# Graph network with four residual layers: basis products begun in the first unit, four PSUM places there, and other moves

### What is the reference?

```python
def rgcn_gate_layer(x, row, col, edge_type, basis, att, gate_w, root, bias):
    w = jnp.einsum('rb,bio->rio', att, basis)          # 2 from 30 matrices of 512 x 512
    ...
    return agg + x @ root + bias

x = _layernorm(x + gcn(x) + x)      # batch_norm, gelu and the identity inside
x = _layernorm(x + sage(x))
x = _layernorm(x + rgcn(x))
x = _layernorm(x + mlp(x))
```

### Which lines change?

Basis products go in quarters, and 23 of 120 quarters now stand in unit 0; so the input is loaded a second time, into `xr`, for the join. Unit 0's dense tiles use four PSUM places and six transposed buffers. Its aggregation runs in column chunks of 512, 512 and 256, each evicted and measured by itself. Groups of the first mix end with a window. The first weights are loaded after the first group, and their maximum is taken later. The last unit's bias is added to the stored residual in unit 4, so that the last unit's tile takes one addition less; its load is issued earlier.

```diff
-PARTS = 5
+PARTS = 3
...
+        GROUP_BLOCKS = [6, 6, 6, 6, 5, 5, 6]
+        SHARES = [(i + 1) * PAIRS // n - i * PAIRS // n for n in GROUP_BLOCKS for i in range(n)]
...
-            return (w + 1) * rest // NWIN - w * rest // NWIN
+            return SHARES[w]
...
-            ("agg", 4, 1): [("bias", 6)],
+            ("dense", 4, 9): [("bias", 6)],
...
-        HALVES = {
-            ("dense", 1): [0, 0, 0, 0, 1, 1, 1, 1, 1, 1],
-            ("agg", 1): [1, 1, 1, 1, 0, 1, 0, 1, 0, 1],
-            ("dense", 2): [1, 1, 1, 1, 1, 2, 1, 1, 2, 1],
-            ("dense", 3): [2] * NT,
-            ("agg", 3): [3, 3, 3, 3, 3, 0, 0, 0, 0, 0],
+        QUARTERS = {
+            ("dense", 0): [0, 0, 1, 0, 1, 1, 1, 0, 1, 1],
+            ("agg", 0): [6, 4, 4, 3, 0],
+            ("dense", 1): [0, 0, 0, 0, 2, 2, 2, 2, 2, 2],
+            ("agg", 1): [2, 2, 1, 1, 1, 2, 1, 2, 1, 1],
+            ("dense", 2): [1, 1, 2, 2, 2, 2, 2, 2, 2, 2],
+            ("dense", 3): [3, 4, 3, 4, 3, 4, 3, 4, 3, 4],
+            ("agg", 3): [4, 4, 4, 4, 2, 0, 0, 0, 0, 0],
...
-        HT_RING = {0: ["w1a", "w1b", "a", "b"], 2: ["a", "b", "fara", "farb"], 3: ["a", "b", "wsta", "wstb"],
+        HT_RING = {0: ["w1a", "w1b", "mida", "midb", "a", "b"], 2: ["a", "b", "fara", "farb"], 3: ["a", "b", "wsta", "wstb"],
...
+        def dense_bank(u, t, m):
+            if u == 0:
+                return (Dp[:, 0, 0, :], Dp[:, 1, 0, :], T[:, 0, :], T[:, 1, :])[t % 4]
+            return Dp[:, t % 2, m, :]
...
-                        wait(pe, s_zlo[u], t - 1)
+                        wait(pe, s_zlo[u], t - 3 if u == 0 else t - 1)
...
-                    if unit["own"] is not None:
+                    if u == NU - 1:
+                        wait(pe, s_v, NT * LN.index(u) + t - 1)
+                    elif unit["own"] is not None:
...
-                    wait(pe, b_ev, b - 1)
-                    for k in range(NT):
...
+                    for i in range(PARTS):
+                        c, w = i * D, min(D, NP - i * D)
+                        wait(pe, b_ev, PARTS * (b - 2) + i + 1)
+                        for k in range(NT):
...
+                        last.then_inc(s_agg[0], 1)
...
+            def load_input(t):
+                if t > 1:
+                    act.wait_ge(s_v, t - 1)
+                else:
+                    act.wait_ge(x_hi, NT)
+                rows = min(P, N - t * P)
+                act.dma_start(xr[0:rows, t % 2, :], x[t * P:t * P + rows, :]).then_inc(e_again[t % 2], 16)
...
+            mixed_out(0)
             load_weights(0, 0)
-            mixed_out(0)
...
+                    if u == 4:
+                        act.wait_ge(s_rb, t + 1)
+                    act.dma_start(xres[ds(t * P, P), :], (w2 if u == 4 else w1)[:, j, :]).then_inc(s_xst[u][j], 16)
...
                         deviation(t, t % 2)
+                        if t < NT - 2:
+                            load_input(t + 2)
...
-            weight_work("counts", 0, 0)
             windows_to(6)
...
+            weight_work("counts", 0, 0)
             windows_to(13)
...
+                        if u == 4:
+                            dve.wait_ge(s_bias[6], 16)
+                            dve.wait_ge(s_r, NT * u + t + 1)
+                            v.tensor_tensor(w2[:, j, :], w1[:, j, :], bias_of(6), ALU.add).then_inc(s_rb, 1)
...
-                    v.scalar_tensor_tensor(acc[:, 0, j, :], Dp[:, j, 0, :], ownc[:, u:u + 1], bias_of(u),
-                                           ALU.mult, ALU.add).then_inc(s_own[u], 1)
-                    dve.wait_ge(s_own[u], t + 1)
...
-                    v.tensor_tensor(w2[:, j, :], acc[:, 0, j, :], xr[:, j, :], ALU.add).then_inc(s_v, 1)
+                    else:
+                        dve.wait_ge(s_r, NT * u + t - 1)
+                    v.scalar_tensor_tensor(w2[:, j, :], Dp[:, j, 0, :], ownc[:, u:u + 1], xr[:, j, :],
+                                           ALU.mult, ALU.add).then_inc(s_v, 1)
...
+                    dve.wait_ge(e_again[j], 16 * (t // 2 + 1))
+                    v.scalar_tensor_tensor(w2[:, j, :], xr[:, j, :], 2.0, Dp[:, j, 2, :], ALU.mult, ALU.add).then_inc(s_v, 1)
...
+                    weight_work("agg", 0, 0)
                     for b in range(KT):
                         block_stats(b)
+                        weight_work("agg", 0, b + 1)
```

More of the change, by code:

```diff
@@ L200, in resnorm_gnn_kernel @@
         LN = [u for u in range(NU) if UNITS[u]["ln"]]
-        e_src, e_dst, e_typ, e_row, e_x = (sem(n) for n in ("e_src", "e_dst", "e_typ", "e_row", "e_x"))
+        e_edge, e_row, e_x = (sem(n) for n in ("e_edge", "e_row", "e_x"))
         s_pad = sem("s_pad")
@@ L242, in resnorm_gnn_kernel @@
         s_wlo = sem("s_wlo")
-        s_hT = {n: sem(f"s_hT_{n}") for n in ("a", "b", "w1a", "w1b", "fara", "farb", "wsta", "wstb", "stga", "stgb")}
+        s_hT = {n: sem(f"s_hT_{n}") for n in ("a", "b", "w1a", "w1b", "mida", "midb", "fara", "farb", "wsta", "wstb", "stga", "stgb")}
         s_d = sem("s_d")
@@ L248, in resnorm_gnn_kernel @@
         s_zlp = {u: sem(f"s_zlp{u}") for u in (3, 4)}
-        s_own = {u: sem(f"s_own{u}") for u in (1, 2, 3, 4, 6)}
+        s_own = {u: sem(f"s_own{u}") for u in (1, 2, 3, 4)}
         s_agg = {u: sem(f"s_agg{u}") for u in range(6)}
@@ L259, in resnorm_gnn_kernel @@
         s_gl = sem("s_gl")
+        s_rb = sem("s_rb")
         s_diag = sem("s_diag")
@@ L267, in resnorm_gnn_kernel @@
         x_sc, x_hi = sem("x_sc"), sem("x_hi")
+        e_again = [sem(f"e_again{j}") for j in range(2)]
         ds = bass.ds
@@ L286, in resnorm_gnn_kernel @@
         DG = Dp[:, 1, 2, 0:2 * NT]
+        GROUP_BLOCKS = [6, 6, 6, 6, 5, 5, 6]
+        assert sum(GROUP_BLOCKS) == NWIN and len(GROUP_BLOCKS) == GROUPS - 1
+        SHARES = [(i + 1) * PAIRS // n - i * PAIRS // n for n in GROUP_BLOCKS for i in range(n)]
         def mix_share(w):
-            rest = PAIRS * (GROUPS - 1)
-            return (w + 1) * rest // NWIN - w * rest // NWIN
+            return SHARES[w]
         def groups_done(w):
-            rest = PAIRS * (GROUPS - 1)
-            return 1 + (w + 1) * rest // NWIN // PAIRS
+            return 1 + sum(SHARES[:w + 1]) // PAIRS
         def mats_of(u):
@@ L370, in loaded @@
             return 16 * at[-1 if last else 0]
-        HALVES = {
-            ("dense", 1): [0, 0, 0, 0, 1, 1, 1, 1, 1, 1],
-            ("agg", 1): [1, 1, 1, 1, 0, 1, 0, 1, 0, 1],
-            ("dense", 2): [1, 1, 1, 1, 1, 2, 1, 1, 2, 1],
-            ("dense", 3): [2] * NT,
-            ("agg", 3): [3, 3, 3, 3, 3, 0, 0, 0, 0, 0],
+        QUARTERS = {
[6 more added lines that the diff above has]
+            ("agg", 3): [4, 4, 4, 4, 2, 0, 0, 0, 0, 0],
         }
-        assert sum(sum(n) for n in HALVES.values()) == 2 * BASES
+        assert sum(sum(n) for n in QUARTERS.values()) == KT * BASES
         SUM_BANK = [(0, 2), (1, 2), (0, 0), (0, 1), (1, 0), (1, 1), (0, 2), (1, 0), (1, 1), (1, 2)]
@@ L399, in resnorm_gnn_kernel @@
         far = Zraw[:, 4 * NT * D - 4 * D:]
-        HT_SLOT = {"a": hT[:, 0], "b": hT[:, 1], "fara": halves_view(far[:, 0:2 * D]), "farb": halves_view(far[:, 2 * D:])}
+        mid = Zraw[:, 3 * NT * D:3 * NT * D + 4 * D]
+        HT_SLOT = {"mida": halves_view(mid[:, 0:2 * D]), "midb": halves_view(mid[:, 2 * D:]), "a": hT[:, 0], "b": hT[:, 1], "fara": halves_view(far[:, 0:2 * D]), "farb": halves_view(far[:, 2 * D:])}
         for n, buffer in (("w1", w1), ("wst", wst), ("stg", stage)):
@@ L403, in resnorm_gnn_kernel @@
                 HT_SLOT[n + side] = halves_view(buffer[:, i, :].bitcast(f16))
-        HT_RING = {0: ["w1a", "w1b", "a", "b"], 2: ["a", "b", "fara", "farb"], 3: ["a", "b", "wsta", "wstb"],
+        HT_RING = {0: ["w1a", "w1b", "mida", "midb", "a", "b"], 2: ["a", "b", "fara", "farb"], 3: ["a", "b", "wsta", "wstb"],
                    4: ["a", "b", "stga", "stgb"], 5: ["a", "b", "stga", "stgb"], 6: ["a", "b", "stga", "stgb"]}
-        HT_NAMES = {(u, t): HT_RING[u][t % 4] if u != 1 else {6: "fara", 7: "farb"}.get(t, "ab"[t % 2])
+        HT_NAMES = {(u, t): HT_RING[u][t % len(HT_RING[u])] if u != 1 else {6: "fara", 7: "farb"}.get(t, "ab"[t % 2])
                     for u in range(NU) for t in range(NT)}
@@ L411, in hT_before, with dense_rows @@
             return [a for a in HT_NAMES if a < (u, t) and HT_NAMES[a] == HT_NAMES[u, t]]
+        def dense_bank(u, t, m):
+            if u == 0:
+                return (Dp[:, 0, 0, :], Dp[:, 1, 0, :], T[:, 0, :], T[:, 1, :])[t % 4]
+            return Dp[:, t % 2, m, :]
+        def dense_rows(u, t, m):
+            return dense_bank(u, t, m).rearrange("p (a d) -> p a d", a=1)
         BACK = {(0, 0): 4, (0, 1): 5, (1, 0): 6, (2, 0): 7, (2, 1): 8, (3, 0): 9}
@@ L443, in _ @@
             load_mix(0, 0, MIX_FIRST)
-            sp.dma_start(dst_i, dst_t).then_inc(e_dst, 16)
-            sp.dma_start(typ_i, typ_t).then_inc(e_typ, 16)
-            sp.dma_start(src_i, src_t).then_inc(e_src, 16)
```

(70 more changed lines are left out.)

### What did one profiled run look like?

The page is one execution under the profiler, slowest core; times in us unless marked ns, Lnnn a source line. Parts: engine busy times, 40 slices in busy tenths (PEclk is TensorE's granted clock), DMA queues, the critical chain, the costliest instruction groups (busy, mean ns, idle before and its releaser), DMA issues.

```text
span 957.8 us, 13083 instructions
## 1 busy us (share of the span) xinstructions
PE 899.9 (94%) x4320; PEld 434.2 (45%) x4320; DVE 684.1 (71%) x1469; ACT 280.2 (29%) x431; POOL 85.5 (9%) x66
## 2 busy tenths in 40 slices
PE   6799999998996999988799799999999999999996
PEld 2354555554554544433344344444444444444442
DVE  6598898854437879798899999999834244442358
ACT  0132345443873313424031211111711131132220
POOL 1000011120111002103021000000600010010000
PEclk9899999999997999999799999999999999999998
DMA  8755565558112495788644675664041014322236
GB/s 285 233 176 155 156 179 163 158 142 186 44 45 67 109 241 167 193 249 160 178 125 128 136 186 157 181 159 116 1 99 34 1 49 115 90 66 44 44 88 195
DMA packets 133371, 126.97 MB, mean 133 GB/s; under 512 B 80417, under 2 KB 80886, under 8 KB 133306
## 3 DMA queue, kind: packets, MB, share of 16 engines
q10 hardware_dynamic: 94784, 57.69, 24.5%
q1 hardware_dynamic: 38522, 68.45, 24.3%
HBM read 95.24 MB, written 12.52 MB: 113 GB/s over the span
## 4 chain that ended last, share of the span: by engine, by line
PE 65%; DVE 19%; DMA 6%; issue 3%; ACT 3%; DVEq 1%; POOL 1%; ACTq 1%; SPq 1%
PE Dp L669 23%; PE Dp L639 22%; PE T L595 9%; PE Dp L551 5%; PE Dp L694 5%; DVE acc L1205 4%; DMA stage<-in_basis 2%; DVE stt L1297 2%; DVE Zraw L1316 1%; DMA wst<-mixd 1%; DVE w L1334 1%; DVE Zraw L1274 1%; DVE S L1282 1%; POOL Zraw L508 1%; DMA Zraw<-in_basis 1%
## 5 line engine op out<-in xcount | busy, mean ns | idle before, releaser
L639 PE MATMUL Dp<-W,hT 128*128 128x512 f16 x816 | 182.9, 383 | 6.6 <-DMA hT<-S 3.2
L669 PE MATMUL Dp<-Zraw,A 128*128 128x512 f16 x800 | 173.0, 379 | 0.0
L1205 DVE SCALAR_TENSOR_TENSOR acc<-stage,att,acc 128x512 f32<-128x512 f32 x232 | 166.6, 788 | 4.0 <-DMA stage<-in_basis 4.0
L669 PE MATMUL Dp<-Zraw,AT 128*128 128x512 f16 x600 | 130.0, 379 | 0.0
L639 PEld LDWEIGHTS Dp<-W,hT 128*128 128x128 f16 x816 | 80.1, 99 | 103.6 <-issue 8.4
L669 PEld LDWEIGHTS Dp<-Zraw,A 128*128 128x128 f16 x800 | 78.3, 98 | 94.4
L1098 DVE TENSOR_SCALAR Zraw<-hT,w 128x640 f16<-128x640 f16 (+1 forms) x240 | 111.1, 463 | 0.1
L669 PEld LDWEIGHTS Dp<-Zraw,AT 128*128 128x128 f16 x600 | 58.7, 98 | 70.8
L1096 DVE TENSOR_SCALAR Zraw<-hT,w 128x128 f16<-128x128 f16 (+1 forms) x240 | 66.7, 278 | 27.0 <-PE Dp L551 18.1
L551 PE MATMUL Dp<-Zraw 128*128 128x320 f16 (+1 forms) x480 | 74.7, 302 | 1.6 <-DVE Zraw L1098 1.0
L922 ACT ACTIVATE Zraw<-Dp,zsc 128x512 f16<-128x512 f32 x50 | 32.2, 684 | 133.7 <-PE Dp L639 131.1
(11 more groups left out here) (169 smaller groups left out, 905.2 us busy)
## 6 DMA issues: line engine op xcount, KB each, us to landing
stage<-in_basis SPq DMA_DIRECT2D x180, 256.0 KB, 2.9
Zraw<-in_basis SPq DMA_DIRECT2D x60, 256.0 KB, 2.9
xres<-w ACTq DMA_DIRECT2D x30, 256.0 KB, 2.3
xr<-xres ACTq DMA_DIRECT2D x30, 256.0 KB, 2.9
wst<-in_Wn ACTq DMA_DIRECT2D x4, 1024.0 KB, 5.7
wst<-in_Ws ACTq DMA_DIRECT2D x4, 1024.0 KB, 5.6
wst<-mixd ACTq DMA_DIRECT2D x4, 1024.0 KB, 5.9
wst<-in_root ACTq DMA_DIRECT2D x3, 1024.0 KB, 5.7
```

The costliest lines, as they stand in the source:

```text
L639: last = nc.tensor.matmul(Dp[:, j, m, :], turned[:, hp, k * P:(k + 1) * P], weights_of(u, m)[:, wp, k, :], start=(n == 0), stop=(n == 3 * ...
L669: last = nc.tensor.matmul(sum_bank(t), a[:, k, ds(t * P, P)], Z[:, r, h, k, :], start=(n == 0), stop=(n == count - 1))
L1205: last = v.scalar_tensor_tensor(part, stage[:, q, :], a, part, ALU.mult, ALU.add)
```

### What were the times without the change?

| what | value |
|---|---|
| time, median of 3 runs | 958.25 us (957.13 to 961.15) |
| the profiled execution, its own time | 959.76 us |
| its span | 957.8 us |
| TensorE busy | 899.9 us, 94% |
| VectorE busy | 684.1 us, 71% |
| ScalarE busy | 280.2 us, 29% |
| mean DMA rate | 133 GB/s |
| mean granted TensorE clock | 0.977 |

### What was expected?

TensorE was taken to bound the kernel, with only its waits to win back: terms of 8, 8 and 3 us make 19 us, less 1.5 us leaves 17.5 us, so 940.5 us, between 933 and 949.

### Faster or slower?

Run time went down by 1.7%.

The kernel took 943.61 us (median of 4 runs, 940.41 to 945.29) against 958.91 us for the kernel before (4 runs). The ratio is 0.9829, with a 95% interval from 0.9808 to 0.9851. The profiled execution was the fastest of the four, 940.41 us, with a span of 938.4 us against 957.8 us before; so the two traces differ by 19.4 us, some 4 us more than the medians.

What follows compares the result with a forecast made beforehand.

Steps and rivals of the forecast that it cites:

- Eight of the 17.0 us of waits for evictions, won by moving basis products: Dense products: TensorE waits 17.0 us for PSUM places VectorE empties late behind basis products; half, 8 us, counted as won.
- The second half of that step, that spreading matters: Second layer's dense stage: six quarters are taken off and the rest spread evenly; no size of its own was given.
- The 12 quarters taken from unit 3's aggregation win nothing: A later aggregation: TensorE doesn't wait there, so taking 12 quarters from it wins nothing.
- Four places win most of 3.6 us: First unit: with four PSUM places it loses most of its 3.6 us wait.
- Groups that end with a window hide 3.0 us: Basis groups: ending them with a window hides the 3.0 us wait for their eviction.
- Two of the 5.5 us wait for a basis tile, by moving the first weights behind the first group: Wait for a basis tile: moving the first weights behind the first group wins 2 of its 5.5 us.
- Chunked batch norm wins nothing net, and the second load of the input costs 1.5 us: Batch norm: quarters before the last block eat the chunks' gain; the second input load may cost 1.5 us through ScalarE's queue.
- Three us at the end: Kernel's end: VectorE sets the pace; one operation of some 0.75 us then follows the last matmul, giving 3 us.
- The way to a slower time, 23 us of quarters on the path of the first aggregation: First aggregation: 17 quarters delay the last block and the join by 23 us, giving 964 us; chance of slower 0.05.

### Why was the prediction right, and where it missed?

The time, 943.6 us against 958.9, lay inside the forecast range of 933 to 949 us, 3 us above the 940.5 us named.

**The main cause** is that VectorE no longer holds up TensorE in unit 2's dense stage, which went from 68.96 to 57.22 us (59.56 us in a second trace of the same kernel). There VectorE empties PSUM and mixes basis matrices in the same queue, and with 24 quarters it was busy for 60.96 us, where TensorE's 240 matmuls take some 52 us at full pace. The change leaves 18 quarters, spread evenly. It needs both halves of the edit: with 24 quarters spread evenly the stage took 65.85 us, with 18 quarters but four together behind tiles 5 and 8 it took 65.82 us, and with all products put back where they stood 67.74 us; these three kernels took 949.3 to 949.7 us against 943.6. So of the 15.3 us by which the medians differ, the places of the basis products are worth some 6; the other 9.6 us stay when they are put back (949.3 us against 958.9) and come from the other parts, below.

A lump by itself is not the trouble: four quarters behind tile 2 left the stage at 58.74 us and the kernel at 943.9 us. GpSimd's split of weights ran beside both lumps and made 5.5 us of work into 7.2 to 7.3 us in each; but behind tile 5 VectorE also waited 4.7 us for basis tiles, and TensorE stood still for 6.69 us instead of 2.53. Why these tiles land late is open.

Step by step:

- **Eight of the 17.0 us of waits for evictions, won by moving basis products.** Right as a mechanism, but the term was sized and attributed wrongly. Of the 17.0 us, 11.9 us lay in unit 2's dense stage; 4.6 us of them stayed, and with the matmuls that no longer run slowly behind a pause, 4.5 us for 96 of them, the stage gave 11.7 us (9.4 us in the second trace), not 8. The four operations that the prediction shows at 460.72 us start when the pause is over; what filled it stands ahead of them, from 447.60 to 459.5 us, with 3.8 us of waits for basis tiles, as the prediction had supposed. The lines of the kernel before:

```profile
419.08 12.14 PE L639 MATMUL Dp<-Zraw 128*128 128x512 f16 x48 [3.35 <-DVE S L1282]
...
447.60 1.42 DVE L1205 SCALAR_TENSOR_TENSOR acc<-stage,att,acc 128x512 f32<-128x512 f32 x2 [0.63 <-DMA stage<-in_basis]
451.74 3.29 DVE L1205 SCALAR_TENSOR_TENSOR acc<-stage,att,acc 128x512 f32<-128x512 f32 x2 [2.73 <-DMA stage<-in_basis]
455.43 4.11 DVE L1205 SCALAR_TENSOR_TENSOR acc<-stage,att,acc 128x512 f32<-128x512 f32 x4 [0.41 <-DMA stage<-in_basis]
...
538.04 17.39 PE L639 MATMUL Dp<-W,wst 128*128 128x512 f16 x72 [5.02 <-DVE S L1282]
```

  The last line is the other 5.0 us. They stand in unit 3 and were still 4.9 us after: there TensorE waits for the gates, which need the logits of the last tile of the aggregation, and no basis product stands before them. The prediction put all four waits down to basis products. In the kernel after:

```profile
516.94 0.22 ACT L958 ACTIVATE gate<-glog 128x20 f32<-128x20 f32 x1
...
519.52 0.74 DVE L1316 SCALAR_TENSOR_TENSOR S<-Dp,ownc,bias 128x512 f32<-128x512 f32 x1
...
520.41 18.33 PE L658 MATMUL Dp<-W,wst 128*128 128x512 f16 x72 [4.93 <-DVE S L1316]
```

- **The second half of that step, that spreading matters,** was named but not priced; with 18 quarters in the old lumps the stage lost 8.6 of the 11.7 us, as much as with 24 quarters spread evenly.
- **The 12 quarters taken from unit 3's aggregation win nothing.** Right: 86.33 us before and after.
- **Four places win most of 3.6 us.** Right in size: unit 0's dense stage got 3.24 us shorter. Of the 3.6 us only 2.99 stood in that stage (the rest in unit 5), but the 12 matmuls behind the wait had taken 4.24 us instead of 2.75. The size hides that the change also delays the first eviction there: with the wait of two places put back, the stage took 37.21 us, 6.1 us more, since two more transposes, 2.73 us of ScalarE's queue, stand ahead of it.
- **Groups that end with a window hide 3.0 us.** Right: this wait is gone from the list. From the end of the wait for a basis tile (the next step) to the end of the counting stage it took 179.76 us before and 176.06 to 177.13 us in seven traces with this part. Waits for VectorE's one-hot columns took 1.8 us of it back (2.8 us after, 1.0 before), so TensorE's idle time in that stretch fell by 1.2 us only, from 5.3 to 4.1; the rest is matmuls that took less time, and why is open.
- **Two of the 5.5 us wait for a basis tile, by moving the first weights behind the first group.** Wrong. The wait was 6.6 us, and from 5.0 to 9.3 us over all seven traces with the moved load; the tile is queued behind the input and was used at 30.14 us against 30.89, and between 28.99 and 32.94 us over the seven. TensorE's first matmul came earlier, at 7.15 us against 8.53, and then waited longer. The counting stage got 4.3 us shorter all the same (2.4 us in the second trace), where this step and the one before it were to give 5.
- **Chunked batch norm wins nothing net, and the second load of the input costs 1.5 us.** Near in sum: aggregation, join and unit 1's dense stage together took 1.7 us longer. With the quarters back where they stood the aggregation took 43.95 us, 1.1 us less than before, so the chunks do win when nothing stands ahead of them; with the quarters ahead of the last block TensorE waits 3.86 us for it instead of 1.58. From there to unit 1's aggregation it took 73.77 us with the quarters put back, against 72.05 before. That these 1.7 us are the second load was not measured by itself.
- **Three us at the end.** Right: 3.25 us, and with the two operations put back the last unit took 35.61 us again instead of 32.42. The price of the bias addition in unit 4, 0.52 us at the start of unit 5, was not foreseen.
- **The way to a slower time, 23 us of quarters on the path of the first aggregation,** didn't come: VectorE waited 21.2 us for that stage's products before, and the quarters fill this time (it was busy for 18.07 of 45.01 us before and for 44.73 of 47.30 us after). With all products put back the aggregation, the join and unit 1's dense stage took 117.72 us instead of 118.77, so the quarters cost 1 us.

Together the terms were 17.5 us; the two traces differ by 19.4 us and the medians by 15.3 us. That the number came so near is in part luck. In the first trace unit 2's dense stage gave 3.7 us more than the forecast, and 1.4 us went to the dense stages of units 3 and 5 (0.87 and 0.52 us), which had no term; in the second trace, 16.2 us shorter than before, that stage gave 1.4 us more and the counting stage 2.6 us less than the forecast.

VectorE's basis products slow down beside GpSimd: in the kernel after, four operations took 4.61 us beside the split of weights (one of them 2.61 us, the others some 0.74) and 2.72 us without it, while an operation with one input in PSUM kept its 0.74 us. The Trainium skill, "SBUF — State Buffer", section "Who interferes with whom", states that a VectorE instruction with two SBUF inputs contends with a GpSimd instruction that reads SBUF, and that one with at most one SBUF input, outside the 2-port modes, doesn't; the trace agrees.

A pause can cost more than itself: with 18 quarters in the old lumps TensorE idled 6.69 us, and behind that its granted clock was 0.50, the lower level of 1.2 GHz, for 5.7 us and then 1.00 again, while it was busy throughout; 48 matmuls took 13.36 us against 10.52 us in the kernel after, whose clock stayed at 1.00 in that stage. Behind its pause of 1.31 us, 24 matmuls took 5.34 us, which is full pace. The Trainium skill, "TensorE: Matmul & The Clock Gate", section "What's actually happening", states that the clock falls to 1.2 GHz when the array idles and rises to 2.4 GHz when it is busy; the trace agrees.

### What carries over to other kernels?

Work put between evictions on the same queue is paid for only once the queue runs out of slack, and then by amount and by place alike: compare that engine's busy time in the stage with TensorE's, and keep lumps away from the moments when transfers land late. Before waits of one line are given to one cause, look at where in the span each of them stands. Where a part of a change hides a delay that another part makes, undoing it alone costs more than it won.

### What was not expected of the hardware?

Traces of the same instructions differed by up to 3.8 us in the counting stage (205.77 to 209.59 us), where a basis tile queued behind the input came into use between 28.99 and 32.94 us; so single traces can't price a microsecond there.
